# Decoder layer with a mixture of experts on one core: parts of the second routing set, a gather and three attention stages in other places

### Which function is being tuned?

```python
h = layer_norm(x, gamma, beta)
keys = h @ Wk.T + bk;  values = h @ Wv.T + bv
kw = exp((keys @ Wka.T + bka) / sqrt(256));  kw = kw / cumsum(kw, axis=1)
x = norm(x + cumsum(kw * keys, axis=1) * values)
# attention: 16 heads of 16 on 77 context rows, then the output projection
x = norm(x + softmax(q(x) @ k(ctx).T / 4, masked) @ v(ctx) @ Wo.T)
# experts: 8 of 256 -> 1024 -> 256, the best two of each token
logits = x @ router_w.T + router_b
w = softmax(top2(logits))
for e in range(8):
    y += cw[e] * (gelu(x @ w1[e].T + b1[e]) @ w2[e].T + b2[e])
out = norm(layer_norm(y + x, ln_w, ln_b))
```

### What was edited?

On VectorE, `indices(5)`, the table add of the second set and `weigh_output(2)` with `add_input(2)` move out of the loop over tiles to a place right behind `later_map()`. On GpSimd, `map_tiles(1)` and `load_tile(FIRST)` move from the start of iteration 2 to iteration 1, ahead of the scatter of tile 0 (`store_tile`). In the first stage, four stages of the last piece come one step later, the sum of piece 5 comes in step 20 instead of 19, the second choice of the first set one step later, and its three marking stages one step later too.

```diff
--- before.py
+++ after.py
@@ -89,13 +89,14 @@
 RPARTS = tuple(min(j1 - j0, KD) for _, j0, j1 in PIECES)
 AHEAD_OF_SCORES = {"moments": 23, "normalise": 21, "turn": 17, "keys": 16, "key_weights": 15, "sum": 12, "invert0": 11,
                    "invert1": 10, "values": 10, "pool": 9, "times": 8, "attention": 9, "add": 8, "x1": 7, "x1_turn": 6, "queries": 5}
+LATE_OF_LAST = ("add", "x1", "x1_turn", "queries")
 FIRST_STEPS = {
     2: {"invert0": 0, "invert1": 1, "pool": 2, "times": 2, "attention": 2, "add": 3, "x1": 4, "x1_turn": 4, "queries": 5},
     3: {"turn": 1, "keys": 2, "key_weights": 3, "sum": 5, "invert0": 6, "invert1": 7, "values": 5, "pool": 8, "times": 9, "attention": 9, "add": 10, "x1": 10, "x1_turn": 11,
         "queries": 12},
     4: {"turn": 8, "keys": 9, "key_weights": 10, "sum": 12, "invert0": 14, "invert1": 15, "values": 13, "pool": 16, "times": 16,
         "attention": 16, "add": 17, "x1": 18, "x1_turn": 19, "queries": 20},
-    5: {"moments": 13, "normalise": 14, "turn": 15, "keys": 16, "key_weights": 17, "sum": 19, "invert0": 20, "invert1": 21, "values": 21,
+    5: {"moments": 13, "normalise": 14, "turn": 15, "keys": 16, "key_weights": 17, "sum": 20, "invert0": 20, "invert1": 21, "values": 21,
         "pool": 22, "times": 23, "attention": 23, "add": 25, "x1": 26, "x1_turn": 27, "queries": 28}}
 
 
@@ -104,7 +105,8 @@
         return None
     if p in FIRST_STEPS:
         return FIRST_STEPS[p].get(stage)
-    return (p - 1) * 2 * QUADS - 2 - AHEAD_OF_SCORES[stage]
+    late = 1 if p == NP - 1 and stage in LATE_OF_LAST else 0
+    return (p - 1) * 2 * QUADS - 2 - AHEAD_OF_SCORES[stage] + late
 
 
 def piece_at(stage, H):
@@ -827,9 +829,6 @@
                 pool.tensor_tensor(rstd[:, t % 4, c:c + 1], veps[:, t % 2, c:c + 1], mhalf[:, 0:1], ALU.pow).then_inc(rstd_out, 1)
 
             for t in range(LAST_TILE):
-                if t + AHEAD == FIRST:
-                    map_tiles(1)
-                    load_tile(FIRST)
                 if t == 0:
                     load_base(1)
                 invert(t)
@@ -842,6 +841,9 @@
                 if t == LAST_TILE - 1:
                     outer_shift(LAST_TILE - 2)
                 add_bias(t + 1)
+                if t == 1:
+                    map_tiles(1)
+                    load_tile(FIRST)
                 if 1 <= t < LAST_TILE - 1:
                     pool.wait_ge(o_ready, t)
                     store_tile(t - 1)
@@ -1276,7 +1278,7 @@
                     first_top(0)
                 if H == RANKS_STEP - 6:
                     first_hot(0)
-                if H == RANKS_STEP - 3:
+                if H == RANKS_STEP - 2:
                     second_choice(0)
                 if H == RANKS_STEP:
                     first_map()
@@ -1288,11 +1290,11 @@
                 if H == RANKS_STEP + 8:
                     dve.wait_ge(pos_mm, 1)
                     dve.tensor_copy(first_token_of, table_psum(0)).then_inc(table_ready, 1)
-                if H == RANKS_STEP + 3:
+                if H == RANKS_STEP + 4:
                     mark_positions(0)
-                if H == RANKS_STEP + 4:
+                if H == RANKS_STEP + 5:
                     mark_columns(0)
-                if H == RANKS_STEP + 5:
+                if H == RANKS_STEP + 6:
                     mark_tokens(0)
             steps = [0]
 
@@ -1556,6 +1558,7 @@
             add_input(1)
             indices(3)
             indices(4)
+            indices(5)
             mark_positions(LAST)
             mark_columns(LAST)
             mark_tokens(LAST)
@@ -1563,6 +1566,11 @@
             row(inner_norm(0))
             sum_row(1)
             later_map()
+            dve.wait_ge(pos_mm, LAST + 1)
+            dve.tensor_tensor(token_of[:, 0:P], table_psum(LAST), first_token_of, ALU.add).then_inc(table_ready, 1)
+            weigh_output(2)
+            add_input(2)
+
             def last_tokens():
                 dve.wait_ge(load_ready, SLOT_TILES)
                 for n in range(2):
@@ -1594,18 +1602,16 @@
                 outer_norm(t - 2)
                 if t + 2 == FIRST:
                     dve.wait_ge(map_ready, 2 * MAPS)
-                if 4 < t + 2 < SLOT_TILES:
+                if 5 < t + 2 < SLOT_TILES:
                     indices(t + 2)
                 if t == LAST_TILE - 2:
                     last_tokens()
                 if t == LAST_TILE - 1:
                     mark_same()
                     last_input()
-                if t == 2:
-                    dve.wait_ge(pos_mm, LAST + 1)
-                    dve.tensor_tensor(token_of[:, 0:P], table_psum(LAST), first_token_of, ALU.add).then_inc(table_ready, 1)
-                weigh_output(t)
-                add_input(t)
+                if t > 2:
+                    weigh_output(t)
+                    add_input(t)
                 sum_row(t)
             last_row()
             inner_row(LAST_TILE - 1)
```

### What does the profiler show before the change?

How to read it: one execution, slowest core, us unless ns; L and a number is a source line. 1 busy time by engine, 2 the same in 40 slices (tenths; PEclk the granted TensorE clock), 3 DMA queues, 4 the chain that set the end, 5 groups by cost and what they waited for, 6 DMA issues and landing times.

```text
span 513.4 us, 10963 instructions
## 1 busy us (share of the span) xinstructions
PE 488.7 (95%) x3306; PEld 440.1 (86%) x3306; DVE 359.4 (70%) x1034; ACT 266.0 (52%) x879; POOL 268.5 (52%) x409
## 2 busy tenths in 40 slices
PE   6999999999999899999989999999999999999990
PEld 6778787888888688999879999999999999999990
DVE  5988596685759885348777776676667666676674
ACT  5766778585866677653333443344433443344320
POOL 4324343232323524156467777676667666667556
PEclk9999999999999999999999999999999999999996
DMA  8059722745565535465167776655666566666420
GB/s 238 14 165 349 238 75 76 259 161 179 169 225 172 198 132 189 135 235 190 40 212 233 241 222 224 221 192 190 230 217 213 179 229 221 228 200 217 142 58 1
DMA packets 57536, 93.84 MB, mean 183 GB/s; under 512 B 12143, under 2 KB 49273, under 8 KB 52359
## 3 DMA queue, kind: packets, MB, share of 16 engines
q1 hardware_dynamic: 50231, 80.05, 46.3%
q0 software_dynamic: 5616, 12.82, 8.7%
q10 hardware_dynamic: 1632, 0.27, 0.3%
HBM read 65.64 MB, written 30.32 MB: 187 GB/s over the span
## 4 chain that ended last, share of the span: by engine, by line
PE 32%; DVE 21%; issue 17%; POOL 16%; DMA 6%; ACT 4%; POOLq 1%; DVEq 0%; ACTq 0%; SPq 0%
PE psum_b L1645 7%; PE psum_a L1744 5%; PE psum_v L1779 5%; POOL routing L803 4%; POOL out L812 4%; DVE routing L1506 3%; DMA work<-weighed_outputs,routing 3%; POOL work L799 2%; PE psum_m L1797 2%; DVE work L1520 2%; POOL front_then_w_ring L757 2%; DMA weighed_outputs<-work 2%; POOL work L794 2%; DVE work L1522 2%; PE psum_c L1765 2%
## 5 line engine op out<-in xcount | busy, mean ns | idle before, releaser
L1048 ACT ACTIVATE front_then_w_ring<-psum_b,front_then_w_ring 128x128 f32<-128x128 f32 x160 | 45.5, 369 | 72.4 <-PE psum_b L1898 71.1
L1048 ACT ACTIVATE front_then_w_ring<-psum_a,front_then_w_ring 128x128 f32<-128x128 f32 x152 | 43.4, 368 | 73.4 <-PE psum_a L1898 69.9
L1898 PEld LDWEIGHTS psum_b<-front_then_w_ring 128*128 128x128 f32 x640 | 74.6, 192 | 0.9
L1898 PE MATMUL psum_b<-front_then_w_ring 128*128 128x128 f32 x640 | 75.1, 275 | 0.0
L1923 PE MATMUL psum_v<-expert_w,front_then_w_ring 128*128 x320 | 72.6, 379 | 0.9 <-DVE work L1501 0.9
L1898 PEld LDWEIGHTS psum_a<-front_then_w_ring 128*128 128x128 f32 x608 | 70.9, 192 | 0.9
L1898 PE MATMUL psum_a<-front_then_w_ring 128*128 128x128 f32 x608 | 71.2, 275 | 0.0
L931 ACT ACTIVATE work<-psum_a,score_max 128x77 f32<-128x77 f32 x256 | 62.2, 335 | 15.9 <-DVE score_max L1237 15.8
L1923 PE MATMUL psum_c<-expert_w,front_then_w_ring 128*128 x304 | 69.1, 380 | 0.4 <-issue 0.4
L1923 PEld LDWEIGHTS psum_v<-expert_w,front_then_w_ring 128*128 128x128 f32 x320 | 59.3, 190 | 8.4 <-issue 1.1
L1923 PEld LDWEIGHTS psum_c<-expert_w,front_then_w_ring 128*128 128x128 f32 x304 | 56.2, 190 | 7.4 <-issue 0.6
(11 more groups left out here) (262 smaller groups left out, 880.3 us busy)
## 6 DMA issues: line engine op xcount, KB each, us to landing
front_then_w_ring<-in_w1b SPq DMA_DIRECT2D x39, 1028.0 KB
weighed_outputs<-routing SPq DMA_DIRECT2D x16, 1024.0 KB, 6.3
expert_w<-in_w SPq DMA_DIRECT2D x8, 1024.0 KB, 10.6
weighed_outputs<-work SPq DMA_DIRECT2D x37, 128.0 KB
token_rows<-front_then_w_ring SPq DMA_DIRECT2D x16, 128.0 KB
token_rows<-routing SPq DMA_DIRECT2D x1, 1152.0 KB, 5.3
second_buffers<-in_x SPq DMA_DIRECT2D x4, 256.0 KB, 4.8
front_weights_then_tail<-in_b SPq DMA_DIRECT2D x1, 1024.0 KB, 9.4
```

Source lines behind the costliest of these rows:

```text
L1048: last = act.activation(hidT[t % 2][:, c, :], src[:, n, q * P:(q + 1) * P], ACT.Gelu, bias=bias[:, c:c + 1])
L1898: last = pe.matmul(dst[:, n, q * P:(q + 1) * P], w1[:, k, c * P:(c + 1) * P], xtT[t % 2][:, k, :], start=(k == 0), stop=(k == KD - 1))
```

### What were the times without the change?

| | before |
|---|---|
| time, median of 3 runs | 516.15 us |
| time of the profiled execution | 515.19 us |
| its span | 513.4 us |
| TensorE busy | 488.7 us (95%) |
| VectorE busy | 359.4 us (70%) |
| ScalarE busy | 266.0 us (52%) |
| GpSimd busy | 268.5 us (52%) |
| mean granted TensorE clock | 0.991 |

### What was expected?

The prediction took TensorE to bound the kernel behind 210 us. From 516.15 us it took 2.85 of idle time, added 0.8 returning at tile 8 and took 0.2 for attention: 513.9 us, range 512.4 to 515.5.

### Did it help?

Change in run time: -0.92%.

The changed kernel takes 512.45 us (median of 17 runs, 510.54 to 516.03) against 517.49 us for the kernel before on the same chips (median of 17, 515.45 to 521.04). The ratio is 0.9908, 95% interval 0.9888 to 0.9929: 4.8 us less by the ratio, with an interval of 3.7 to 5.8 us. The kernel before had shown 516.15 us in 3 runs; its 17 runs lie 1.3 us higher. The profiled executions took 512.43 us (span 510.7) and 515.19 us (span 513.4).

The account below looks back on a forecast made before the run.

Parts of the forecast that it names:

- the 2.25 us that was forecast: Whole kernel: the fall from the base of 516.15 us to the predicted 513.9 us.
- a smaller effect: Whole kernel: a time within 0.5% of the kernel before, given a chance of 0.52; slower by over 0.5% had 0.06.
- TensorE sets the end: Behind 210 us: TensorE, busy 237.69 of 238.00 us between 262 and 500 us, bounds the time; saved idle time reaches the end.
- 0.87, 1.59 and 0.39 us, 2.85 us in all: TensorE's idle time ahead of tile 4's down product, ahead of tile 7's turning, and in issue behind that; all goes.
- the 0.39 us: TensorE issue time behind the stall at the turning of tile 7, counted in the 2.85 us to be saved.
- 0.8 us returns at tile 8: Tile 8's gather moves 2.0 us forward, TensorE 2.85 us; if the gather needs all its 3.58 us, 0.8 us of waiting returns.
- nothing more builds up behind tile 8: Experts behind tile 8: GpSimd's round of about 6.2 us is shorter than TensorE's 7.25, so no further waiting accumulates.
- the 2.05 forecast: Experts' net gain: 2.85 us of TensorE idle time saved, less 0.8 us of waiting returned at tile 8.
- the moves inside attention give 0.2 us, a guess: Attention stage: TensorE is busy nine tenths or more of almost every slice, so the moves there were put at 0.2 us.
- The way to no gain that the prediction named: Attention stage: shifted sum and last piece's late residual make TensorE wait 3 us more, ending at 516.9 us; no separate chance.

### Why the kernel became faster, and where the prediction was right and wrong

The change took 4.8 us (ratio 0.9908, 0.9888 to 0.9929) off a kernel that TensorE bounds. One half of the cause lies in the attention stage: VectorE's moments of the last piece (residual and statistics for its norm), its second choice of experts and its marks got steps in which they no longer hold up the maximum of the scores, for which ScalarE and then TensorE waited. Those moves alone gave 514.34 us, ratio 0.9935, and brought the first expert tile 2.44 us forward. The other half lies in the experts: the waits of 0.87 us ahead of the down product of tile 4 and of 1.59 us ahead of the turning of tile 7 went. Those moves alone gave 514.83 us, ratio 0.9944. The two don't add up (0.65% and 0.56% alone, 0.92% together), because a TensorE that comes earlier waits for the gathers of tiles 8 and 13.

The prediction was 513.9 us with a range of 512.4 to 515.5, from a base of 516.15 us. The time of 512.45 us lies 0.05 us inside the range, and with luck: the fall of 4.8 us is twice the 2.25 us that was forecast, and the base of 3 runs was 1.3 us under the median of 17. As ratios, the range ended at 0.9927 and the measured 0.9908 lies beyond it. A gain of over 0.5% had been given a chance of 0.42, less than the 0.52 for a smaller effect. Places in the traces are given as before, set against the start of the context values' product near 15 us. Point by point:

- That TensorE sets the end, and that what is saved in its waits reaches it: right. The last tile came 3.52 us earlier and the span shrank by the same within 0.1 us.
- That the weighing ahead of the norms and the earlier gather take away 0.87, 1.59 and 0.39 us, 2.85 us in all: right in mechanism, too small in size. From the turning of tile 0 to that of tile 7 the changed kernel needed 2.89 us less, but the 0.39 us lie behind tile 7 and are not in this. With no wait for a gather left (each gather from tile 8 on issued one iteration earlier) another 0.71 us was won between tiles 7 and 8. The waits were thus worth 3.6 us: TensorE takes up its pace late behind each.
- That 0.8 us returns at tile 8 because GpSimd moves 2.0 us and TensorE 2.85: right in mechanism. GpSimd's gather of tile 8 started 2.15 us earlier (265.85 us before, 261.99 us in the changed kernel, less the 1.71 us by which the experts' stage began earlier there), and TensorE waited 0.57 us for it. The cost was larger than the wait: from tile 7 to 8 and from 8 to 9 TensorE took 7.98 and 7.73 us in place of 7.24, 1.2 us in all.
- That nothing more builds up behind tile 8, because GpSimd's round of 6.2 us is shorter than TensorE's 7.25: wrong. The 6.2 us was one round; the next one in the kernel before took 7.32 us, and from tile 8 to 13 the changed kernel's rounds took 7.0 us on average and up to 7.78. In the last of them GpSimd waited 1.84 us for a store of weighed outputs to land, issued the gather of tile 13 at 297.08 us, and TensorE waited until 302.40 us. Tiles 13 and 14 cost 1.15 us. In all 2.5 us came back and not 0.8: with the gathers issued one iteration earlier TensorE waited for none, and tile 14 came 6.01 us ahead of the kernel before and not 3.52. The experts' net gain was 1.1 us in place of the 2.05 forecast.
- That the moves inside attention give 0.2 us, a guess: this is the step that failed most. They gave 2.43 us. The guess rested on slices of nine tenths and more, which still leave a tenth of 12.8 us. Three waits of 0.83, 0.32 and 0.69 us could be read beside the changed steps, and all three went, with another 0.6 us around them. With the last piece's stages moved alone only 0.25 us came; with the second choice moved too 1.59 us; the marks alone gave 0.87 us. In the kernel before, the maximum of the next step stood behind the moments until 171.57 us; in the changed one it runs at 169.65 us, although its opening was 0.72 us longer.
- Left out of the sum: the price that a stall has beyond its length. Two kernels kept the stall at tile 7, one with only the last piece's stages moved (a wait of 1.64 us) and one with only the marks moved (1.95 us). In their profiled executions the granted clock fell behind it, and the down product of tile 5 took 5.40 us in place of 3.72. Filling the stall of the kernel before with seven idle products, without ending it sooner, made that kernel faster: ratio 0.9972 (0.9954 to 0.9990), 1.5 us. Both profiled executions of the kernel before kept the full clock behind waits of 1.59 and 1.52 us, but 7 of 36 of its executions had a mean granted clock of 0.988 or 0.989, which none of 44 executions of kernels without the open stall had. By the mean clocks, 0.9909 and 0.9920, this price is about 0.5 us on average, an estimate. With the 3.5 us of the traces that makes 4.0 us, inside the measured 3.7 to 5.8; that it is the whole of the 4.8 us is not shown. The Trainium skill ("TensorE: Matmul & The Clock Gate", Part 1: The HAM clock gate) says that the clock has two levels, 1.2 and 2.4 GHz, the lower one for an idle array. It also says that how many first matmuls of one kernel run at the lower level varies from run to run. The openings here vary in their durations: 18 idle products took 3.61 us in one profile of the kernel before and 4.21 us in that of the changed kernel, where 14 of the same took 1.73 us in the filled stall. The clock column of the profile reads 1.00 in these openings all the same.

The way to no gain that the prediction named, the late stages of the last piece holding TensorE up, did not come. It came near when these stages were moved without the second choice: the wait behind grew from 0.32 to 0.95 us, and of the 0.83 us that went only 0.25 us was won.

### What carries over to other kernels?

Before a reordering is priced, list the bottleneck engine's waits beside every step that the change moves, not only beside the largest move; a wait that names one engine (ScalarE's exponentials here) is followed back to what that engine waited for (a maximum behind 1.9 us of other work on VectorE). Two pieces of side work that are harmless each in a step of their own can cost a wait when they share one. A bottleneck engine that is brought forward meets its suppliers sooner, so the slack of every later supply is recomputed with the longest of its rounds, not with one of them. A short wait is priced at more than its length: here waits of 0.57 and 0.52 us cost 1.2 and 1.15 us.

### What was not expected of the hardware?

- A stall of 1.6 to 1.95 us on TensorE could be followed by the lower of its two clocks: 16 products took 5.40 us in place of 3.72, at a mean granted clock of 0.83 and 0.75 in two windows of 4 us from 262 us on. With stalls of 1.52 and 1.59 us it stayed at 1.00 in the executions profiled.
- Seven idle products in such a stall saved 1.5 us (0.5 to 2.4) of the median although they ended nothing sooner.
- A gather of 128 rows lands at very different distances from its issue: the one at 261.99 us was there at 264.86 (2.9 us), the one at 297.08 at 302.40 us (5.3 us), in one execution of the changed kernel.
